# First expert layer computed transposed, in three f16 terms, with weights split by GpSimd

## The chip, the cores and the metric

The kernel runs on one core of one Trainium2 chip. The metric is the device time of that core in microseconds. The inputs lie in the chip's memory when it starts, and the output has to lie there when it ends.

## What is computed

A layer norm of x (2 x 1024 tokens of 128 channels), then two branches of it: causal attention with 16 heads of 64, and a mixture of 64 experts, three per token, at most 64 tokens each. The output is x + attention * silu(experts).

```python
x = L0_attn_x                                    # (2, 1024, 128)
xn = _layernorm(x, axis=-1)
# attention, 16 heads: scores = k q^T, masked, softmax(scores / 8) v, then W_O, summed over heads
s = _L0_attn_ref(xn, W_Q, W_K, W_V, W_O)
# experts: D = 128, H = 512, E = 64, K = 3, C = 64
logits = xf @ gate_w + gate_b
top_l, top_i = jax.lax.top_k(logits, K)
gates = jax.nn.softmax(top_l, axis=-1)
# pos: which place a token has in its expert's buffer; those at C or beyond are dropped
buf = jnp.zeros((E, C, D), x.dtype).at[fe, pos].set(xf[tok], mode='drop')
h = jax.nn.gelu(jnp.einsum('ecd,edh->ech', buf, w1) + b1[:, None, :], approximate=False)
y = jnp.einsum('ech,ehd->ecd', h, w2) + b2[:, None, :]
rows = y[fe, jnp.minimum(pos, C - 1)] * (fg * valid)[:, None]
out = jnp.zeros_like(xf).at[tok].add(rows)
x = x + s * silu(out)
```

## The kernel before

Every engine has its own program, in strict order, and they meet through semaphores. The work is a software pipeline over the 8 pairs of heads: `body(p, kind)` is issued with kind "first" (p = 0), "second" (1), "mid" (2 to 6, a hardware loop), "last" (7) and "end" (a rest of the last pair). One middle iteration starts at 340.1 us of the trace and ends at 418.4; the others of its kind are alike.

**The backbone of an iteration** is 32 steps (ITEMS): two batches, eight row tiles of 128 rows (i = 0 to 7), two heads. In step s TensorE multiplies the scores of item s into `ps_s[s % 2]` (lines 618, 619, and the mask 621), VectorE takes the row minimum (1047), ScalarE the exponential into `probs` (787), and TensorE transposes the probabilities of item s - 2 in blocks of 128 into `ps_t` (633). ScalarE (806) and, for the later row tiles, VectorE (1062) copy them to `probsT`. With i the tiles grow from 128 to 1024 columns. Scores s need the end of exponential s - 2, since they write the same PSUM tile.

**Everything else** is a "misc use", and each takes one of two PSUM banks `ps_m`, in turn. Tables (FIRST, SECOND, MIDDLE, FINAL, line 91 on) say behind which step's transposes a use stands on TensorE; ScalarE and VectorE handle it in the same step, behind their own part of the backbone. A use waits on TensorE until the use two before it has freed the bank. The uses: `q`, `k`, `v` projections (575, 579; the f16 high half of q and k by ScalarE, 754, the low half by VectorE, 922, which then frees the bank), `rsum` (transposed reciprocals of the row sums, 661, copied by 842; 813 widens them first), `pv` (probabilities times values, 682, scaled into z by 1091), `out` (690, added to `s_acc` by 1100), and the experts' four:
- `tok`: the pair's 128 tokens, loaded from `slots_dram`, are transposed (697) and copied to `tokT` by VectorE (1104).
- `up`: tokens stationary (64 columns for each of two experts), 512 hidden channels of w1 moving, in f32 (701). VectorE adds b1, which a DMA has spread over the rows, into `hid` (1108). The hidden layer has tokens on the partitions.
- `hidT`: after the gelu (ScalarE, 872, all five pairs of an iteration in step 2 of the next) four transposes (707), copied by ScalarE (848).
- `down`: eight matmuls (714), b2 added by VectorE (1115), stored to `results_dram`.

Each middle iteration does five pairs of experts: `tok` and `up` of this one's pairs, gelu, `hidT` and `down` of the last one's. Two pairs more are done in the last iteration alone (their gelus in step 9), 32 pairs in all. In step 19 ScalarE (746) and VectorE (928) split the next heads' weights `w_qkv` into f16 halves `w_hl`; both operands of VectorE's lie in SBUF.

**At the end** GpSimd waits for all results to be stored, then issues 48 indirect gathers (551), some 1.3 us apart. VectorE sums three of them for each token (1018, 1021), ScalarE takes the silu, VectorE multiplies and adds x, and SyncE stores. In the loop GpSimd does nothing.

**SyncE** issues the loads: for a pair of experts the tokens, w1 as one DMA and b1 as two, w2 and b2 as two each; for a pair of heads three.

Of the kernel before, what the change touches and what calls it, by code (L numbers as in the profile page):

```python
# [56 lines left out]
HB = HID // P  # L57
EPS = 1e-5
# [20 lines left out]
def chunk_plan():  # L79
# [33 lines left out]
    16: [("out", 0, 0), ("v", 1, 1)], 17: [("rsum", 0, 1)], 18: [("tok", 0)], 19: [("tok", 1), ("up", 0)],  # L113
# [6 lines left out]
    1: [("tok", 5), ("q", 1, 0), ("rsum", 1, 1)], 3: [("tok", 6), ("pv", 1, 1), ("hidT", 0)], 4: [("up", 5)],  # L120
    5: [("hidT", 1)], 6: [("down", 0), ("q", 1, 1), ("k", 1, 0)], 7: [("down", 1), ("hidT", 2), ("hidT", 3)],
    8: [("down", 2), ("hidT", 4)], 9: [("out", 1, 1), ("down", 3), ("up", 6)],
    10: [("down", 4), ("hidT", 5), ("hidT", 6)], 11: [("down", 5), ("down", 6), ("k", 1, 1)], 12: [("v", 1, 0)],
# [20 lines left out]
CHUNKS = len(CHUNK)  # L144
USES = {kind: len(PLAN[kind][1]) for kind in KINDS}
# [7 lines left out]
GELUS = {"mid": {2: range(MID_FFN)}, "last": {2: range(MID_FFN), 9: (5, 6)}}  # L153
# [15 lines left out]
def build(nc, x, wq, wk, wv, wo, gate_w, gate_b, w1, b1, w2, b2, out):  # L169
# [6 lines left out]
    with ExitStack() as ctx:  # L176
# [6 lines left out]
        def sem(name):  # L183
# [39 lines left out]
        w1_sb = sb("w1_sb", [P, 3, 2, HID])  # L223
        b1_sb = sb("b1_sb", [P, 3, HID])
        w2_sb = sb("w2_sb", [P, MID_FFN, 2, HB, D])
        b2_sb = sb("b2_sb", [P, MID_FFN, D])
        tokT = sb("tokT", [P, 2, P])
        hid = sb("hid", [P, MID_FFN, HID])
        hidT = sb("hidT", [P, 2, HB, P])
# [76 lines left out]
        ffn_in = [sem(f"ffn_in{e}") for e in range(MID_FFN)]  # L306
# [30 lines left out]

        def iterations(eng, body):
# [12 lines left out]
        def _(sp):  # L351
# [4 lines left out]
            def load_heads(pair):  # L356
                for i, w in enumerate((wq, wk, wv)):
                    sp.dma_start(w_qkv[:, i, :], w[pair, :, :]).then_inc(w_in, 16)
# [13 lines left out]
            def load_tok(pair, e):  # L372
                sp.dma_start(tok[:, e % 3, :], slots[bass.ds(pair * P, P), :]).then_inc(ffn_in[e], 16)
# [5 lines left out]
            def load_first_layer(pair, e):  # L379
                sp.dma_start(w1_sb[:, e % 3, :, :],  # L380
                             w1[bass.ds(pair * 2, 2), :, :].rearrange("e d h -> d e h")).then_inc(ffn_in[e], 16)
                for i in range(2):
                    sp.dma_start(b1_sb[64 * i:64 * i + 64, e % 3, :],
                                 b1[bass.ds(pair * 2 + i, 1), :].to_broadcast([64, HID])).then_inc(ffn_in[e], 16)

            def load_down(pair, e):
                for i in range(2):
                    sp.dma_start(w2_sb[:, e, i, :, :].rearrange("p a b -> p (a b)"),
                                 w2[bass.ds(pair * 2 + i, 1), :, :].rearrange("e (p t) d -> (e p) (t d)", t=HB)
                                 ).then_inc(down_in[e], 16)  # L390
                    sp.dma_start(b2_sb[64 * i:64 * i + 64, e, :],
                                 b2[bass.ds(pair * 2 + i, 1), :].to_broadcast([64, D])).then_inc(down_in[e], 16)
# [772 lines left out]
```

## Time and profile before

| | before |
|---|---|
| median of 3 runs | 684.41 us (684.33 to 684.69) |
| the profiled execution | 685.96 us |
| its span in the trace | 684.1 us |
| instructions | 15188 |
| TensorE matmul busy | 630.0 us, 92% |
| TensorE weight load busy (beside it) | 407.2 us, 60% |
| VectorE busy | 442.8 us, 65% |
| ScalarE busy | 436.3 us, 64% |
| GpSimd busy | 100.4 us, 15% |
| granted TensorE clock, mean | 0.98 |

The page gives the busy time of each engine, and for every group of instructions the mean time of one. Matmuls are pipelined: the time that one holds TensorE is read from the start of it (or of its group) to the start of what follows, not from its own duration. PE is TensorE, PEld its weight load, DVE VectorE, ACT ScalarE, POOL GpSimd and SP SyncE. L701 is line 701 of the kernel before.

### The profile page before, as it was taken

What the parts mean: (1) busy time and instruction counts of PE and PEld (TensorE: products, weight loads), DVE (VectorE), ACT (ScalarE), POOL (GpSimd) and SP (SyncE); (2) the same over time, 40 slices, a digit from 0 to 9 for tenths busy, and PEclk for the clock granted to TensorE, in tenths of its full rate; (3) what the DMA queues carried; (4) which work ended last, traced back from release to release, by engine and by line L of the source; (5) the groups of instructions that cost most, each with busy time, mean ns of one, the idle gap of its engine ahead of it and who ended that gap; (6) DMA issues with size and microseconds to landing.
All of it is one profiled execution on the core that took longest, in us unless ns stands there. A gap on an engine that the chain in (4) does not pass through costs nothing.

```text
span 684.1 us, 15188 instructions
## 1 busy us (share of the span) xinstructions
PE 630.0 (92%) x4888; PEld 407.2 (60%) x4888; DVE 442.8 (65%) x834; ACT 436.3 (64%) x1032; POOL 100.4 (15%) x113
## 2 busy tenths in 40 slices
PE   4588999799999999999999999999999999998970
PEld 1555565465666666775667656775667656675540
DVE  7689474665747575665846665675846657366773
ACT  3465655664686658775687648865587656876540
POOL 2001777300000000000000000000000000017773
PEclk9989999999999999999999999999999999999995
DMA  3605941231814576057723477056732466226122
GB/s 97 210 2 128 317 104 40 52 105 54 221 39 103 162 194 183 7 138 214 204 80 90 143 190 213 4 142 182 194 123 59 138 195 184 76 74 166 51 63 76
DMA packets 66068, 85.82 MB, mean 125 GB/s; under 512 B 10280, under 2 KB 31164, under 8 KB 66032
## 3 DMA queue, kind: packets, MB, share of 16 engines
q1 hardware_dynamic: 62960, 80.84, 42.4%
q0 software_dynamic: 3072, 4.52, 2.4%
q8 instruction: 20, 0.33, 0.2%
q14 instruction: 16, 0.13, 0.1%
HBM read 53.54 MB, written 8.39 MB: 91 GB/s over the span
## 4 chain that ended last, share of the span: by engine, by line
PE 73%; DVE 9%; POOL 6%; issue 5%; ACT 3%; DMA 1%; SPq 1%; POOLq 0%; DVEq 0%; ACTq 0%
PE ps_m L682 16%; PE ps_t L633 15%; PE ps_s L618 8%; PE ps_s L619 7%; PE ps_m L701 5%; PE ps_m L714 5%; PE ps_m L575 5%; POOL w_sb L551 4%; PE ps_m L690 3%; PE ps_m L707 3%; DVE row_min L1047 3%; PE ps_m L579 2%; POOL b_sb L551 2%; PE ps_m L661 2%; PE ps_s L621 2%
## 5 line engine op out<-in xcount | busy, mean ns | idle before, releaser
L787 ACT ACTIVATE probs<-ps_s,row_min 128x128 f32<-128x128 f32 (+7 forms) x256 | 190.2, 743 | 206.9 <-DVE row_min L1047 203.3
L1047 DVE TENSOR_REDUCE row_min<-ps_s 128x1 f32<-128x128 f32 (+7 forms) x256 | 191.0, 753 | 59.0 <-PE ps_s L621 55.6
L633 PE MATMUL ps_t<-ident,probs 128*128 128x128 f32 x1152 | 177.6, 277 | 10.6 <-DVE probsT L1062 5.9
L633 PEld LDWEIGHTS ps_t<-ident,probs 128*128 128x128 f32 x1152 | 123.7, 141 | 34.8 <-ACT probsT L806 10.2
L618 PE MATMUL ps_s<-q_hl,k_hh 128*128 128x512 f16 (+3 forms) x384 | 126.8, 330 | 13.6 <-ACT probs L787 9.7
L682 PE MATMUL ps_m<-probsT,v_sb 128*64 128x512 f32 (+3 forms) x768 | 130.9, 490 | 0.3 <-ACT probsT L806 0.3
L619 PE MATMUL ps_s<-q_hl,k_ll 128*128 128x512 f16 (+3 forms) x384 | 120.7, 328 | 0.0
L806 ACT ACTIVATE probsT<-ps_t 128x128 f32<-128x128 f32 (+3 forms) x256 | 111.1, 434 | 2.6 <-PE ps_t L633 1.8
L551 POOL DMA_INDIRECT w_sb<-results_dram,from_slot x36 | 36.5, 1014 | 495.0 <-DMA results_dram<-y_sb 484.4
L682 PEld LDWEIGHTS ps_m<-probsT,v_sb 128*64 128x64 f32 x768 | 52.7, 137 | 77.7 <-issue 68.7
L1062 DVE COPY probsT<-ps_t 128x512 f32<-128x512 f32 x128 | 87.3, 682 | 6.2 <-PE ps_t L633 6.2
L922 DVE SCALAR_TENSOR_TENSOR parts<-ps_m,parts 128x512 f16<-128x512 f32 x64 | 42.1, 687 | 57.4 <-ACT parts L754 57.4
L618 PEld LDWEIGHTS ps_s<-q_hl,k_hh 128*128 128x128 f16 x384 | 38.0, 99 | 65.3 <-issue 24.1
L1091 DVE TENSOR_TENSOR z_sb<-ps_m,rec_rows 128x512 f32<-128x512 f32 x32 | 22.0, 688 | 67.5 <-PE ps_m L682 67.4
L621 PE MATMUL ps_s<-mask,ident_b 128*128 128x128 bf16 x256 | 56.3, 220 | 0.0
L542 POOL DMA_INDIRECT slots_dram<-xn,to_slot x48 | 46.9, 977 | 61.8 <-issue 61.8
L575 PE MATMUL ps_m<-xT_hl,w_hl 128*128 128x512 f16 x192 | 52.1, 403 | 1.7 <-DVE parts L922 1.0
L787 ACT ACTIVATION_READ_ACCUMULATOR probs<-ps_s,row_min 128x1 f32 x256 | 50.9, 199 | 0.0
L619 PEld LDWEIGHTS ps_s<-q_hl,k_ll 128*128 128x128 f16 x384 | 37.9, 99 | 20.3 <-issue 0.6
L754 ACT ACTIVATE parts<-ps_m 128x512 f16<-128x512 f32 x64 | 36.2, 603 | 6.1 <-PE ps_m L575 6.0
L690 PE MATMUL ps_m<-w_o,z_sb 128*128 128x128 f32 x256 | 34.3, 278 | 2.7 <-issue 2.7
L690 PEld LDWEIGHTS ps_m<-w_o,z_sb 128*128 128x128 f32 x256 | 30.9, 191 | 7.0 <-DVE tokT L1104 4.1
(94 smaller groups left out, 585.9 us busy)
## 6 DMA issues: line engine op xcount, KB each, us to landing
w_sb<-w_in SPq DMA_DIRECT2D x32, 512.0 KB, 3.6
w_sb<-w_in SPq DMA_DIRECT2D x64, 256.0 KB
q_hl<-parts SPq DMA_DIRECT2D x64, 128.0 KB
k_hh<-parts SPq DMA_DIRECT2D x64, 128.0 KB
k_ll<-parts SPq DMA_DIRECT2D x64, 128.0 KB
b_sb<-b_in SPq DMA_DIRECT2D x64, 128.0 KB, 3.6
slots_dram<-w_sb SPq DMA_DIRECT2D x4, 512.0 KB, 4.1
b_sb<-b_in SPq DMA_DIRECT2D x64, 32.0 KB
```

What stands on the lines that cost most here:

```text
L551: pool.indirect_dma_start(gathered[t // GRP][:, t % GRP, k, :], None, results, bass.IndirectOffsetOnAxis(ap=from_slot[:, n:n + 1], axis=0) ...
L575: last = pe.matmul(ps_m[bank][:, :], w, x[:, at:at + W4], start=(m == 0), stop=(m == 2))
L618: pe.matmul(o, k_hh[b][:, h, rows], q_hl[b][:, h, cols], start=True, stop=False)
L619: last = pe.matmul(o, k_ll[b][:, h, rows], q_hl[b][:, h, cols], start=False, stop=not has_diagonal)
L621: last = pe.matmul(ps_s[t % 2][:, P * i:n], ident_b[:, :], mask[:, :], start=False, stop=True)
L633: last = pe.transpose(ps_t[n % 2][:, P * (j % GRP):P * (j % GRP) + P], probs[:, t % SLOTS, P * j:P * j + P], ident[:, :])
L682: last = pe.matmul(o[DH * h:DH * h + DH, off:W4], v_sb[b][:, j, DH * h:DH * h + DH], probsT[g][:, h, j, off:W4], start=(j == 0), stop=(j = ...
L690: last = pe.matmul(o[:, P * i:P * i + P], z_sb[:, g, P * i:P * i + P], w_o[:, :], start=True, stop=True)
L787: act.activation(probs[:, t % SLOTS, 0:n], ps_s[t % 2][:, 0:n], ACT.Exp, bias=row_min[:, t % 4:t % 4 + 1], scale=-1.0, accum_out=row_sum[: ...
L806: act.activation(probsT[g][:, h, GRP * g:i + 1, P * (i % GRP):P * (i % GRP) + P], ps_t[n % 2][:, 0:P * m].rearrange("p (a b) -> p a b", b= ...
L1047: dve.tensor_reduce(row_min[:, t % 4:t % 4 + 1], ps_s[t % 2][:, 0:P * (i + 1)], AX_X, ALU.min).then_inc(min_ready, 1)
L1062: dve.tensor_copy(probsT[1][:, h, 0:GRP, P * (i % GRP):P * (i % GRP) + P], ps_t[n % 2][:, :].rearrange("p (a b) -> p a b", b=P)).then_inc( ...
```

## The change

- **The first layer is transposed.** Its output now has hidden channels on the partitions: for each of four blocks of 128 channels and each of the two experts, w1's block (128x128) is stationary and the expert's 64 tokens move. In place of f32, three f16 matmuls add up: high weights by high tokens, high by low, low by high. `hid` then is what the second layer takes as its stationary operand, and `hidT` is gone from all tables, on TensorE and on ScalarE. b1 is one value per partition and block, spread by VectorE's operand.
- **The tokens are split.** ScalarE writes the f16 high half of the transposed tokens from PSUM (`tok_high`), VectorE subtracts it and writes the low half, and this frees the bank. An iteration's first two token blocks are one use now, `toks`, with 256 columns and one ScalarE and one VectorE instruction.
- **w1 is split by GpSimd**, a copy and a subtraction of 1024 columns for each pair, 64 instructions between its scatters and its gathers. A split waits until the matmuls of the pair two before it are through.
- **The tables**: MIDDLE and SECOND lose `hidT` and join the two `tok`; the rest keeps its step. FINAL is laid out anew, with the last two `down` in step 10 in place of 11, and their gelus in step 7 in place of 9.
- **Loads are joined**: w1 with b1, w2 with b2 (laid out by the host), and the three head weights: one DMA each.

```diff
 MIDDLE = {
-    1: [("rsum", 1, 1)], 2: [("pv", 1, 1)], 4: [("out", 1, 1), ("hidT", 0)], 5: [("q", 1, 0), ("q", 1, 1)],
-    7: [("down", 0), ("hidT", 1)], 8: [("tok", 0)], 9: [("tok", 1), ("down", 1), ("hidT", 2)],
-    10: [("hidT", 3)], 11: [("k", 1, 0), ("k", 1, 1)], 12: [("down", 2), ("down", 3)],
-    13: [("hidT", 4), ("v", 1, 0)], 14: [("rsum", 0, 0), ("up", 0)], 15: [("pv", 0, 0)],
+    1: [("rsum", 1, 1)], 2: [("pv", 1, 1)], 4: [("out", 1, 1)], 5: [("q", 1, 0), ("q", 1, 1)],
+    7: [("down", 0)], 8: [("toks", 0)], 9: [("down", 1)],
+    11: [("k", 1, 0), ("k", 1, 1)], 12: [("down", 2), ("down", 3)],
+    13: [("v", 1, 0)], 14: [("rsum", 0, 0), ("up", 0)], 15: [("pv", 0, 0)],
     16: [("out", 0, 0), ("v", 1, 1)], 17: [("rsum", 0, 1)], 19: [("tok", 2), ("up", 1)], 20: [("down", 4)],
     21: [("q", 0, 0), ("q", 0, 1)], 23: [("k", 0, 0), ("pv", 0, 1)], 25: [("tok", 3), ("up", 2), ("out", 0, 1)],
     26: [("rsum", 1, 0), ("k", 0, 1)], 27: [("pv", 1, 0)], 28: [("up", 3)], 29: [("tok", 4), ("v", 0, 0)],
...
-GELUS = {"mid": {2: range(MID_FFN)}, "last": {2: range(MID_FFN), 9: (5, 6)}}
+GELUS = {"mid": {2: range(MID_FFN)}, "last": {2: range(MID_FFN), 7: (5, 6)}}
...
+            for u in range(E // 2):
+                e = unit_slot(u)
+                pool.wait_ge(w1_in[e], 16 * (u // MID_FFN + 1))
+                if u >= 2:
+                    p, kind, use = up_use(u - 1 if e == 0 else u - 2)
+                    pool.wait_ge(misc_ready, misc(p, kind, use)[2] + 1)
+                link(2 + u, pool.tensor_copy(w1_hl[:, e % 2, 0, :], w1_sb[:, e % 3, 0:2 * HID]))
+                pool.tensor_tensor(w1_hl[:, e % 2, 1, :], w1_sb[:, e % 3, 0:2 * HID], w1_hl[:, e % 2, 0, :],
+                                   ALU.subtract).then_inc(w1_split, 1)
...
                     if what == "up":
-                        wait_misc_done(pe, p, kind, ("tok", own))
-                        for i in range(2):
-                            last = pe.matmul(o[64 * i:64 * i + 64, :], tokT[:, e % 2, 64 * i:64 * i + 64],
-                                             w1_sb[:, e % 3, i, :], start=True, stop=True)
+                        wait_misc_done(pe, p, kind, tok_use(own))
+                        pe.wait_ge(w1_split, (p - (2 if own >= MID_FFN else 1)) * MID_FFN + own + 1)
+                        for j in range(HB):
+                            for i in range(2):
+                                cols = slice(P * j + 64 * i, P * j + 64 * i + 64)
+                                at = HID * i + P * j
+                                for m, (w, x) in enumerate(((0, 0), (0, 1), (1, 0))):
+                                    last = pe.matmul(o[:, cols], w1_hl[:, e % 2, w, at:at + P],
+                                                     tokT_hl[:, x, e % 2, 64 * i:64 * i + 64],
+                                                     start=(m == 0), stop=(m == 2))
                         return last
-                    if what == "hidT":
-                        pe.wait_ge(gelu_done, (p - 2) * MID_FFN + own + 1)
-                        for j in range(HB):
-                            last = pe.transpose(o[:, P * j:P * j + P],
-                                                hid[:, e, :].rearrange("p (r t) -> p t r", t=HB)[:, j, :], ident[:, :])
-                        return last
...
-                    elif what == "hidT":
-                        e = use[1]
-                        if e >= 2:
-                            wait_misc_ready(act, p, kind, ("down", e - 2))
+                    elif what in ("tok", "toks"):
+                        e, n = use[1] % MID_FFN % 2, 2 if what == "toks" else 1
                         wait_misc_ready(act, p, kind, use)
-                        act.activation(hidT[:, e % 2, :, :].rearrange("p a b -> p (a b)"), ps_m[bank][:, :],
-                                       ACT.Copy).then_inc(misc_done[bank], 1)
+                        act.activation(tokT_hl[:, 0, e:e + n, :].rearrange("p a b -> p (a b)"), ps_m[bank][:, 0:P * n],
+                                       ACT.Copy).then_inc(tok_high, 1)
...
-                    elif what == "tok":
-                        e = use[1] % MID_FFN
-                        wait_misc_ready(dve, p, kind, use)
-                        dve.tensor_copy(tokT[:, e % 2, :], ps_m[bank][:, 0:P]).then_inc(misc_done[bank], 1)
+                    elif what in ("tok", "toks"):
+                        e, n = use[1] % MID_FFN % 2, 2 if what == "toks" else 1
+                        dve.wait_ge(tok_high, 4 * (p - 1) + TOK_ORDER[use] + 1)
+                        dve.tensor_tensor(tokT_hl[:, 1, e:e + n, :].rearrange("p a b -> p (a b)"),
+                                          ps_m[bank][:, 0:P * n],
+                                          tokT_hl[:, 0, e:e + n, :].rearrange("p a b -> p (a b)"),
+                                          ALU.subtract).then_inc(misc_done[bank], 1)
```

VectorE in steps 8 to 10 of a middle iteration, before (1047 is the row minimum, 1104 the copy of the tokens, 1115 the addition of b2):

```order
L1047 TENSOR_REDUCE row_min<-ps_s 128x1
L1068 RECIPROCAL row_rec<-row_sum 128x8
L331 REGISTER_ALU
L1104 COPY tokT<-ps_m 128x128
L1046 REGISTER_ALU
L1047 TENSOR_REDUCE row_min<-ps_s 128x1
L331 REGISTER_ALU
L1104 COPY tokT<-ps_m 128x128
L331 REGISTER_ALU
L1115 TENSOR_TENSOR y_sb<-ps_m,b_sb 128x128
L1046 REGISTER_ALU
L1047 TENSOR_REDUCE row_min<-ps_s 128x1
```

Each of the two copies stands behind the minimum of its step. The same place in the changed kernel (1069 is the row minimum, 1126 the tokens' low half, 1142 the addition of b2):

```order
L1069 TENSOR_REDUCE row_min<-ps_s 128x1
L1090 RECIPROCAL row_rec<-row_sum 128x8
L1125 ISA
L1126 TENSOR_TENSOR tokT_hl<-ps_m,tokT_hl 128x256
L1068 REGISTER_ALU
L1069 TENSOR_REDUCE row_min<-ps_s 128x1
L334 REGISTER_ALU
L1142 TENSOR_TENSOR y_sb<-ps_m,w_sb 128x128
L1068 REGISTER_ALU
L1069 TENSOR_REDUCE row_min<-ps_s 128x1
```

One instruction for both token blocks stands ahead of minimum 9, and it waits for ScalarE's high half. ScalarE in steps 8 and 9 of a middle iteration of the changed kernel (811 is the exponential, 830 the probsT copy, 837 the widened reciprocals, 870 the tokens' high half):

```order
L811 ACTIVATE probs,row_sum<-ps_s,row_min 128x640
L828 REGISTER_ALU
L830 ACTIVATE probsT<-ps_t 128x4x128
L836 ISA
L837 ACTIVATE rec_wide<-row_rec 128x512
L334 REGISTER_ALU
L870 ACTIVATE tokT_hl<-ps_m 128x256
L805 REGISTER_ALU
L811 ACTIVATE probs,row_sum<-ps_s,row_min 128x640
```

The high half stands behind the exponential, the copy and the widening of step 8, and ahead of exponential 9. The hidT copies that stood ahead of exponential 8 and behind the probsT copy of step 9 are gone.

## Rows read from the trace of the kernel before

**Rows 1.** Busy time by stretch, a middle iteration (with the columns' line).

```profile
core 0: us, PE busy (x) PEld busy (x) DVE busy (x) ACT busy (x) POOL busy (x), PEclk, DMA share, GB/s
...
340.10:418.40 78.30, 78.30 (x616) 50.82 (x614) 50.17 (x84) 54.27 (x131) 0.00 (x0) 1.00 0.51 140
```

**Rows 2.** The page's chain of work that ended last, by engine.

```profile
PE 73%; DVE 9%; POOL 6%; issue 5%; ACT 3%; DMA 1%; SPq 1%; POOLq 0%; DVEq 0%; ACTq 0%
```

**Rows 3.** Timeline, step 25 of it: start, duration, engine, line, operation.

```profile
399.16 1.08 PE L701 MATMUL ps_m<-w_sb,tokT 128*64 128x512 f32 x4
...
400.17 1.16 PE L690 MATMUL ps_m<-w_o,z_sb 128*128 128x128 f32 x8
```

**Rows 4.** Timeline of TensorE in the first iteration's routing.

```profile
51.38 0.60 PE L653 MATMUL ps_m<-b_sb,ones_b 128*128 128x64 bf16 x15
51.81 0.81 PE L575 MATMUL ps_m<-xT_hl,w_hl 128*128 128x512 f16 x3
```

**Rows 5.** Timeline of TensorE, step 13: hidden transposes and what follows.

```profile
370.49 0.64 PE L707 MATMUL ps_m<-ident,hid 128*128 128x128 f32 x4
370.97 0.83 PE L579 MATMUL ps_m<-w_hl,xT_hl 128*128 128x128 f16 x12
```

**Rows 6.** Groups by line and form: ScalarE copies of 256 and 128 columns.

```profile
L806 ACT ACTIVATE probsT<-ps_t 128x256 f32<-128x256 f32 x64 | 24.2, 378 | 0.0
...
L806 ACT ACTIVATE probsT<-ps_t 128x128 f32<-128x128 f32 x64 | 17.3, 271 | 0.0
```

**Rows 7.** Waits: who, for whom, us in total, times, longest.

```profile
PEld ps_m L690 <- DVE tokT L1104: 4.1, 5, 0.8
```

**Rows 8.** Timeline of ScalarE, step 25.

```profile
400.32 0.79 ACT L787 ACTIVATE probs<-ps_s,row_min 128x640 f32<-128x640 f32 x1
...
401.09 0.60 ACT L806 ACTIVATE probsT<-ps_t 128x512 f32<-128x512 f32 x1
```

**Rows 9.** Timeline, steps 8 to 11.

```profile
358.66 0.82 ACT L787 ACTIVATE probs<-ps_s,row_min 128x640 f32<-128x640 f32 x1
...
358.89 0.82 DVE L1047 TENSOR_REDUCE row_min<-ps_s 128x1 f32<-128x640 f32 x1
...
359.90 0.67 ACT L813 ACTIVATE rec_wide<-row_rec 128x512 f32<-128x512 f32 x1
...
360.42 0.84 ACT L787 ACTIVATE probs<-ps_s,row_min 128x640 f32<-128x640 f32 x1
...
362.69 0.38 PE L618 MATMUL ps_s<-q_hl,k_hh 128*128 128x512 f16 x1
```

**Rows 10.** Timeline, steps 21 to 23.

```profile
389.48 1.29 DVE L922 SCALAR_TENSOR_TENSOR parts<-ps_m,parts 128x512 f16<-128x512 f32 x2 [1.50 <-ACT parts L754]
...
391.12 5.81 PE L682 MATMUL ps_m<-probsT,v_sb 128*64 128x512 f32 x32
```

**Rows 11.** Timeline, second iteration, steps 18 and 19.

```profile
147.79 1.08 PE L701 MATMUL ps_m<-w_sb,tokT 128*64 128x512 f32 x4
...
147.95 0.27 ACT L806 ACTIVATE probsT<-ps_t 128x128 f32<-128x128 f32 x1
```

**Rows 12.** Timeline, last iteration, steps 9 to 12.

```profile
601.13 1.28 ACT L872 ACT_TABLE_LOAD   x1
...
604.89 0.90 ACT L787 ACTIVATE probs<-ps_s,row_min 128x768 f32<-128x768 f32 x1
...
605.44 0.38 PE L618 MATMUL ps_s<-q_hl,k_hh 128*128 128x512 f16 x1
...
606.79 1.97 PE L714 MATMUL ps_m<-w_sb,hidT 128*64 128x128 f32 x32
...
611.63 1.04 POOL L551 DMA_INDIRECT w_sb<-results_dram,from_slot  x1 [484.36 <-DMA results_dram<-y_sb]
```

**Rows 13.** Groups by line and form: GpSimd's writes of 1024 and 2048 columns.

```profile
L532 POOL MEMSET w_sb<- 128x1024 f32 x1 | 0.9, 942 | 0.0
...
L535 POOL MEMSET s_acc<- 128x2048 f32 x1 | 1.8, 1807 | 12.8 <-DVE xn L915 12.8
```

**Rows 14.** Timeline of TensorE, step 30: up 4.

```profile
413.81 1.08 PE L701 MATMUL ps_m<-w_sb,tokT 128*64 128x512 f32 x4
```

More of the change, by code:

```diff
@@ L119 @@
 FINAL = {
[L120 to L123, printed above, removed]
+    1: [("toks", 5), ("q", 1, 0), ("rsum", 1, 1)], 3: [("pv", 1, 1), ("down", 0)], 4: [("up", 5), ("down", 1)],
+    5: [("up", 6)], 6: [("down", 2), ("q", 1, 1), ("k", 1, 0)], 7: [("down", 3)], 8: [("down", 4)],
+    9: [("out", 1, 1)], 10: [("down", 5), ("down", 6)], 11: [("k", 1, 1)], 12: [("v", 1, 0)],
     14: [("rsum", 0, 0)], 15: [("pv", 0, 0)], 19: [("rsum", 0, 1)], 21: [("v", 1, 1)], 23: [("pv", 0, 1)],
@@ L144 @@
 CHUNKS = len(CHUNK)
+TOK_ORDER = {("toks", 0): 0, ("tok", 2): 1, ("tok", 3): 2, ("tok", 4): 3, ("toks", 5): 0}
 USES = {kind: len(PLAN[kind][1]) for kind in KINDS}
@@ L336, in wait_misc_done, with tok_use, unit_slot, up_use @@
             eng.wait_ge(misc_done[bank], before + 1)
+        def tok_use(own):
+            first = own - own % MID_FFN
+            return ("toks", first) if own - first < 2 else ("tok", own)
+        def unit_slot(u):
+            return u % MID_FFN
+        def up_use(u):
+            p = min(1 + u // MID_FFN, LAST)
+            kind = "second" if p == 1 else "mid" if p < LAST else "last"
+            return p, kind, ("up", u % MID_FFN if kind != "last" else u - MID_FFN * (LAST - 2))
         def iterations(eng, body):
@@ L704, in misc_use @@
-                    if what == "hidT":
-                        pe.wait_ge(gelu_done, (p - 2) * MID_FFN + own + 1)
-                        for j in range(HB):
-                            last = pe.transpose(o[:, P * j:P * j + P],
-                                                hid[:, e, :].rearrange("p (r t) -> p t r", t=HB)[:, j, :], ident[:, :])
-                        return last
-                    wait_misc_done(pe, p, kind, ("hidT", own))
-                    pe.wait_ge(down_in[e], 64 * (p - 1) if own < MID_FFN else 64 * p)
+                    if what in ("tok", "toks"):
+                        for n in range(2 if what == "toks" else 1):
+                            pe.wait_ge(tok_in[e + n], 16 * p)
+                            last = pe.transpose(o[:, P * n:P * n + P], tok[:, (e + n) % 3, :], ident[:, :])
+                        return last
@@ L712, in misc_use @@
+                    pe.wait_ge(gelu_done, (p - 2) * MID_FFN + own + 1)
+                    pe.wait_ge(down_in[e], 16 * (p - 1) if own < MID_FFN else 16 * p)
                     for j in range(HB):
                         for i in range(2):
[L714 to L715 removed]
+                            at = P * j + 64 * i
+                            last = pe.matmul(o[64 * i:64 * i + 64, 0:D], hid[:, e, at:at + 64],
+                                             w2_sb[:, e, HID * i + D * j:HID * i + D * j + D],
+                                             start=(j == 0), stop=(j == HB - 1))
```

93 lines of the change are left out of this document (45 added, 48 removed).

## The prediction

> **What bounds the kernel now.** I read the span cut into stretches first. In a middle iteration of the pair loop, which lasts 78.3 us and runs five times, TensorE is busy for all of it, VectorE for 50 us and ScalarE for 54 us [rows 1]. The chain of work that ended last agrees: 73% of it is TensorE [rows 2]. So whatever leaves TensorE's queue is a gain, unless TensorE then waits. VectorE and ScalarE have room on average, but they work strictly in order, so I next read the timeline around each place that the change touches.
>
> **What leaves TensorE.** Three things change in it, 32 times (once for each pair of experts).
> - The first layer: four records of 512 columns, two at a time. From the start of such a group to the start of what follows it is 1.01 us (399.16 to 400.17) [rows 3]. It becomes 24 matmuls of 64 columns in f16 with 128x128 weights. The nearest row is the routing's: 15 bf16 matmuls of exactly that shape from 51.38 to 51.81, so 28.7 ns each [rows 4], and 24 make 0.69 us. Gain 0.32 us, 10 us in all. Bound from the other side by the 128-column f16 matmuls (12 in 0.83 us, 69 ns each) [rows 5] it would be 1.66 us and a loss of 0.65; I take the routing's row, which has the same shape and an equally wide type.
> - The transposes of the gelu's output: gone. Where nothing waits, such a group holds TensorE for 0.48 us (370.49 to 370.97) [rows 5]. 32 of them are 15.4 us.
> - The transposes of the tokens stay as many; only their places differ (two go together as "toks").
>
> TensorE's own sum is so 4.0 us less per middle iteration and 25.6 us less in all. That is the whole saving only if nobody else is late.
>
> **What is added.** A token block is now freed in two steps: ScalarE writes the f16 high part, then VectorE subtracts it and frees the PSUM bank. Before, one VectorE copy did it. ScalarE's step costs 0.27 us for 128 columns and 0.38 us for 256 [rows 6], and for VectorE's subtraction of the same columns I take 0.3 and 0.4 us, an estimate from those two. Both engines have these microseconds. What costs is the place: ScalarE reaches it only behind the exponential and the probsT copy of the same step, and VectorE stands still meanwhile, with the next row minimum behind it in its queue. I follow one middle iteration.
>
> *Step 25 (tok 3, up 2, out(0,1)).* The out matmuls take the bank that tok 3 holds. Already before, TensorE's weight load waits there for VectorE's tokT copy, 0.8 us at most, in five iterations [rows 7]. After: ScalarE begins exponential 25 at 400.32 and its copy at 401.09 [rows 8]; none of this moves, since it hangs on the end of the pv matmuls ahead. 0.5 us later, at 401.6, comes the high part (0.27), at 401.9 VectorE's subtraction (0.3), and out starts at 402.3 instead of 400.17 [rows 3]. That is +2.15 us on TensorE. Minimum 26 moves by as much, so everything behind keeps its distance and TensorE does not make it up.
>
> *Steps 4 to 13 (four of the five hidden transposes were here).* The toks pair stands in step 8. Exponential 8 cannot start earlier than now (358.66, just behind its minimum); behind it are a copy and the widening at 359.90 [rows 9], a little earlier without the hidT copy. Then the high part from 360.25 to 360.65, VectorE's low part to 361.1, and only then minimum 9, which before ran at 358.89. Exponential 9 starts at 362.0 instead of 360.42. Scores 11 need its end, 362.9, and before they stood at 362.69 [rows 9]. So the time of the removed transposes there is waited away: TensorE would have been there over 1 us earlier. Exponential 10 and the probsT copies are late by about 0.6 us too, which adds some 0.3 us until the fifth transposition (0.48 us, step 13) is taken out. Net for steps 4 to 13: about 0 instead of -2.4.
>
> *Steps 14 to 24.* Up 0 and up 1 give 0.64 us, but pv(0,1) starts 0.35 us behind the last low half of q, 389.48 plus 1.29 us [rows 10], and that chain goes over VectorE, held some 0.3 us by tok 2's new pair of steps. Net 0.
>
> *Steps 26 to 31.* Up 3 gives 0.32, up 4 some 0.2, since it now waits for tok 4's low part.
>
> Sum of a middle iteration: 0 + 0 + 2.15 - 0.5 = +1.7 us, five times +8.5.
>
> **The second iteration.** Up 0 stands one step behind its tokens, at 147.79, when ScalarE is still about to copy (147.95) [rows 11]. Behind that copy the two new steps end at about 149.0: +1.2 us, less 0.3. Two more such meetings (tok 2 in step 20, tok 3 in step 25) cost 1 us each at least, and the ups give back 1.3. Bounds +1 and +4, I take +3.
>
> **The last iteration.** What counts here is the last down matmul, from which the results go out and GpSimd's gathers begin at 611.63 [rows 12]; behind it nothing changes. Step 11's scores and transposes (605.44 to 606.79, 1.35 us) now stand behind it, seven transposes (3.4 us) are gone, two ups give 0.6: -5.4. Against it the two late gelus with their table loads, 3.8 us of ScalarE (601.13 to 604.89) [rows 12], move from step 9 to step 7, in front of exponential 8, and TensorE, which reaches scores 10 in the meantime, waits some 2 us for exponential 8 (an estimate: ScalarE comes out of the block 1.4 us after the down matmuls of step 8, plus the 0.8 us of the exponential). Net -3.5.
>
> **The rest.** The split of w1 lies on GpSimd, idle in the loop. No row has it; writing 1024 columns took 0.94 us and 2048 took 1.81 us [rows 13], so I bound its two instructions by 1.9 and 3.6 us. The tightest one is released by up 2 (399.16) and needed by up 4 (413.81) [rows 3, 14], 14 us later: no cost. The joined loads take work only from queues that nobody waits for; 0, at most -0.5 us at the start.
>
> Sum: 8.5 + 3 - 3.5 = +8.0 us. The profiled execution took 685.96 us with a span of 684.1; the median of the runs is 684.41, 1.5 below it. On the median: 692.4 us. The hand-worked waits may each be off by 0.3 us, which makes 688 to 697.
>
> **The rivals.**
> A, *the waits are covered* (faster): ScalarE takes the high part in time and TensorE keeps its 25.6 us, with 1.35 more from step 11 and the 2 us for the gelus against it: 684.4 - 25.6 - 1.35 + 2 = 659. For it: ScalarE is idle 24 us of each iteration [rows 1]. Against: the idle time lies under the pv matmuls, not in steps 8 and 25. It decides where the waits of a middle iteration, 5.7 us by my working, fall under 4.0.
> B, *the waits are there but about a third smaller*: the middle iterations come out even, and with +1 and -3.5 around them it is about 682 (672 to 688).
> C, *GpSimd holds up VectorE*. In step 19 VectorE splits w_qkv, reading two operands from SBUF, 1.7 us behind up 1, whose end releases GpSimd's next split. If the two engines exclude each other, VectorE waits for the rest of the split, 0.2 to 1.9 us by rows 13; with 1.5 us, on the chain to pv(0,1), six iterations make 9 us: 701.
> The Trainium skill ("SBUF — State Buffer", Who interferes with whom) states just that: a VectorE instruction with two SBUF inputs contends with a GpSimd instruction that reads SBUF, and the second one blocks until the first ends. No row of before has the two side by side, so the trace neither bears it out nor speaks against it.
> D, *it doesn't do what it says*: GpSimd's splits are slow enough, over 14 us, to hold the ups. Nothing near it in rows 13; under 0.02.
>
> **Chances.** My working 0.42, C 0.25, B 0.18, A 0.13, the rest 0.02. Within 0.2% (1.4 us) of 684.4, about what a measurement of this kernel can tell from no change, lies part of B: 0.05. Of B some 0.09 is faster and 0.04 slower. Faster 0.22, same 0.05, slower 0.73. The range leaves out A and the ends: 676 to 704.
>
> **What would show it.** Middle iterations of about 80 us with TensorE idle some 2 us each before the out matmuls of step 25 and the scores of step 11, released by tokT_hl and by probs; 24 first-layer matmuls in 0.7 us; gathers starting 3.5 us earlier after the last iteration's start. Rival A would show a period of 74.3 us, C would show VectorE held for over 1 us at the w_hl split of line 950. I am wrong if ScalarE is not where I put it in steps 8 and 25.

## The result, and the profile after

The changed kernel takes 711.33 us in the median (707.76 to 711.99), the kernel before 684.38: a ratio of 1.038, with a 95% interval of 1.035 to 1.042. It is slower, as forecast, but by 27 us, not 8.

The page of the changed kernel: its span, busy times and the shares of the chain that ended last.

```profile
span 710.2 us, 15837 instructions
...
PE 614.4 (87%) x5400; PEld 412.2 (58%) x5400; DVE 447.5 (63%) x827; ACT 427.0 (60%) x1025; POOL 202.3 (28%) x177
...
PE 45%; DVE 20%; issue 14%; ACT 11%; POOL 6%; DMA 1%; SPq 1%; ACTq 1%; POOLq 0%; DVEq 0%
```

TensorE's share of the chain falls from 73% [rows 2] to 45%, and VectorE's and ScalarE's together rise from 12% to 31%: TensorE now waits for them. The stretches show how much. Busy us and instructions by engine, then granted clock, DMA share and GB/s; the first row is middle iteration 1, the second 4, the third the last iteration from its pv(1,1) to the first gather, and the last two are the end of step 25 and step 26, in middle iterations 2 and 3:

```profile
190.16:273.95 83.79, 76.31 (x694) 51.91 (x693) 51.10 (x84) 52.85 (x129) 16.81 (x11) 0.98 0.40 116
...
440.11:522.36 82.25, 74.76 (x695) 50.84 (x694) 51.11 (x84) 52.86 (x129) 16.20 (x11) 1.00 0.40 118
...
606.70:637.57 30.87, 28.14 (x271) 19.13 (x271) 13.48 (x26) 20.41 (x43) 0.75 (x1) 0.89 0.18 57
333.00:341.00 8.00, 6.16 (x35) 4.73 (x35) 3.47 (x6) 3.70 (x10) 2.83 (x2) 0.79 0.00 0
417.00:425.00 8.00, 6.26 (x45) 4.27 (x47) 4.34 (x7) 3.50 (x9) 2.73 (x2) 1.00 0.00 0
```

A middle iteration lasts 82.25 us, and TensorE works for 74.76 of them. Before, both were 78.3 [rows 1]. So TensorE did shed 3.5 us, and gained 7.5 us of waiting. In middle iterations 1 and 2 the period is 83.8 and 83.9: there the granted clock falls from its upper level (2.4 GHz, 1.00) to a mean of 0.79 over step 25's end and step 26, so part of it ran at 1.2 GHz. Those two are 1.5 and 1.7 us longer for it. From pv(1,1) to pv(1,1) the two traces differ by 2.9 us in the second iteration, 5.5 and 5.6 in middle iterations 1 and 2, 3.9, 4.0 and 4.4 in the others; in the last, up to the first gather, by -0.8. With 0.5 ahead and 0.1 behind, that is the 26.1 us between the spans.

The waits of TensorE: for whom, us in total, times, longest.

```profile
PE ps_t L653 <- ACT probsT L830: 15.4, 21, 1.7
PE ps_s L638 <- ACT probs L811: 14.5, 15, 2.7
PE ps_m L710 <- DVE tokT_hl L1126: 11.5, 5, 2.3
...
PE ps_m L595 <- DVE w_hl L950: 4.3, 5, 0.9
PE ps_m L737 <- DVE tokT_hl L1126: 2.9, 5, 0.6
```

L710 is "out", L737 "down", L595 the q and k projections; L1126 is VectorE's subtraction that frees the token bank. Step 25 of middle iteration 4, timeline of all engines (start, duration, engine and line; in brackets how long the engine had stood idle, and for what):

```profile
497.73 0.27 PE L718 MATMUL ps_m<-ident,tok 128*128 128x128 f32 x1
497.83 0.86 PE L728 MATMUL ps_m<-tokT_hl,w_hl 128*128 128x64 f16 x24
...
498.56 0.63 ACT L837 ACTIVATE rec_wide<-row_rec 128x512 f32<-128x512 f32 x1
...
499.08 0.80 ACT L811 ACTIVATE probs<-ps_s,row_min 128x640 f32<-128x640 f32 x1
...
499.85 0.60 ACT L830 ACTIVATE probsT<-ps_t 128x512 f32<-128x512 f32 x1
499.95 2.13 POOL L563 TENSOR_TENSOR w_hl<-w_sb,w_hl 128x1024 f16<-128x1024 f32 x1
500.33 0.29 ACT L870 ACTIVATE tokT_hl<-ps_m 128x128 f16<-128x128 f32 x1
500.65 0.29 DVE L1126 TENSOR_TENSOR tokT_hl<-ps_m,tokT_hl 128x128 f16<-128x128 f32 x1 [2.35 <-ACT tokT_hl L870]
...
501.00 1.16 PE L710 MATMUL ps_m<-w_o,z_sb 128*128 128x128 f32 x8 [2.30 <-DVE tokT_hl L1126]
```

The transposition is done at 498.0. ScalarE reaches the block at 500.33, behind a widening, an exponential and a copy, and VectorE stands still for 2.35 us meanwhile. The exponential is 9.19 us behind the start of pv(0,1), before it was 9.20 [rows 8, 10], and out(0,1) is 11.11 behind it in place of 9.05 [rows 3, 10]. In step 8 it is the same with the pair. TensorE's wait, 1.73 us, stands ahead of the last transposition before scores 11, and its releaser is ScalarE's probsT copy, not the exponential that the forecast named:

```profile
457.36 0.42 DVE L1126 TENSOR_TENSOR tokT_hl<-ps_m,tokT_hl 128x256 f16<-128x256 f32 x1 [2.12 <-ACT tokT_hl L870]
...
459.98 0.33 PE L653 MATMUL ps_t<-ident,probs 128*128 128x128 f32 x1 [1.73 <-ACT probsT L830]
```

Step 19 of middle iteration 3, GpSimd's split of w1 beside VectorE's split of w_qkv:

```profile
399.67 1.04 POOL L562 CAST w_hl<-w_sb 128x1024 f16<-128x1024 f32 x1 [6.71 <-PE ps_m L728]
...
400.79 2.13 POOL L563 TENSOR_TENSOR w_hl<-w_sb,w_hl 128x1024 f16<-128x1024 f32 x1
400.98 2.35 DVE L950 TENSOR_TENSOR w_hl<-w_qkv,w_hl 128x384 f16<-128x384 f32 x1
...
403.38 0.82 PE L595 MATMUL ps_m<-xT_hl,w_hl 128*128 128x512 f16 x3 [0.87 <-DVE w_hl L950]
```

L950 took 0.56 us before. Now it begins 0.19 us behind GpSimd's subtraction and ends 0.41 us after it, 2.35 us long. That is rival C, as the Trainium skill ("SBUF — State Buffer", Who interferes with whom) has it: the second one blocks until the first has ended.

### The profile page after: what moved, and what is told of

The parts are those of the page before. It is cut to its first block, busy times and chain, and to the rows that moved or that the text cites. A ratio compares the mean times of both kernels' runs of the same rounds, so it can differ in the third digit from the quotient of the medians.

```text
span 710.2 us, 15837 instructions
## 1 busy us (share of the span) xinstructions
PE 614.4 (87%) x5400; PEld 412.2 (58%) x5400; DVE 447.5 (63%) x827; ACT 427.0 (60%) x1025; POOL 202.3 (28%) x177
## 4 chain that ended last, share of the span: by engine, by line
PE 45%; DVE 20%; issue 14%; ACT 11%; POOL 6%; DMA 1%; SPq 1%; ACTq 1%; POOLq 0%; DVEq 0%
PE ps_m L702 15%; DVE row_min L1069 9%; PE ps_t L653 8%; PE ps_s L638 4%; POOL w_sb L571 4%; ACT probs L811 4%; PE ps_s L639 4%; PE ps_m L710 3%; ACT probsT L830 3%; DVE parts L944 2%; PE ps_m L737 2%; ACT parts L778 2%; POOL w_hl L571 2%; PE ps_m L599 2%; PE ps_m L681 2%
## 5 line engine op out<-in xcount | busy, mean ns | idle before, releaser
L653 PE MATMUL ps_t<-ident,probs 128*128 128x128 f32 x1152 | 180.5, 279 | 23.8 <-ACT probsT L830 15.4
L562 POOL CAST w_hl<-w_sb 128x1024 f16<-128x1024 f32 x32 | 33.3, 1039 | 375.7 <-PE ps_m L728 261.8
L639 PE MATMUL ps_s<-q_hl,k_ll 128*128 128x512 f16 (+3 forms) x384 | 122.3, 332 | 0.0
L563 POOL TENSOR_TENSOR w_hl<-w_sb,w_hl 128x1024 f16<-128x1024 f32 x32 | 68.4, 2139 | 2.6
L595 PE MATMUL ps_m<-xT_hl,w_hl 128*128 128x512 f16 x192 | 52.7, 406 | 9.2 <-DVE w_hl L950 4.3
L811 ACT ACTIVATION_READ_ACCUMULATOR probs<-ps_s,row_min 128x1 f32 x256 | 50.4, 197 | 0.0
L710 PE MATMUL ps_m<-w_o,z_sb 128*128 128x128 f32 x256 | 35.9, 286 | 12.4 <-DVE tokT_hl L1126 11.5
```

The costliest lines, as they stand in the source:

```text
L563: pool.tensor_tensor(w1_hl[:, e % 2, 1, :], w1_sb[:, e % 3, 0:2 * HID], w1_hl[:, e % 2, 0, :], ALU.subtract).then_inc(w1_split, 1)
L639: last = pe.matmul(o, k_ll[b][:, h, rows], q_hl[b][:, h, cols], start=False, stop=not has_diagonal)
L653: last = pe.transpose(ps_t[n % 2][:, P * (j % GRP):P * (j % GRP) + P], probs[:, t % SLOTS, P * j:P * j + P], ident[:, :])
L710: last = pe.matmul(o[:, P * i:P * i + P], z_sb[:, g, P * i:P * i + P], w_o[:, :], start=True, stop=True)
L811: act.activation(probs[:, t % SLOTS, 0:n], ps_s[t % 2][:, 0:n], ACT.Exp, bias=row_min[:, t % 4:t % 4 + 1], scale=-1.0, accum_out=row_sum[: ...
```

## The experiments

Two causes are on the table. **S**: the token block's way over ScalarE, which keeps VectorE, the bank and TensorE waiting. **P**: GpSimd's split holding up VectorE's. The question is what each is worth. The table gives medians, the ratio to the kernel before with its 95% interval, and two distances of the middle iterations: from pv(1,1) to pv(0,1), and from there to the next pv(1,1) (in brackets where the granted clock fell in the kernel's trace, and in how many of five).

| kernel | us | ratio | to pv(0,1) | to pv(1,1) |
|---|---|---|---|---|
| before | 684.4 | | 47.7 | 30.6 |
| after | 711.3 | 1.038 (1.035 to 1.042) | 49.8 | 32.5 (34.1, 2) |
| e1: w_hl split in step 18 | 722.1 | 1.053 (1.051 to 1.056) | (52.0, 5) | 32.5 (34.1, 2) |
| e2: tok 3 in step 24 | 701.7 | 1.023 (1.022 to 1.025) | 49.8 | 31.2 |
| e3: both | 706.2 | 1.032 (1.029 to 1.034) | 50.4 (53.3, 1) | 31.2 |
| e4: before + GpSimd copies first | 685.2 | 1.000 (0.999 to 1.001) | 47.7 | 30.6 |
| e5: GpSimd held for w_hl | 706.0 | 1.030 (1.028 to 1.032) | 48.2 | 32.5 (34.1, 4) |
| e6: VectorE alone for the tokens | 672.6 | 0.981 (0.980 to 0.982) | 46.0 | 30.0 |
| e7: e2 and e5 | 694.5 | 1.014 (1.013 to 1.016) | 48.2 | 31.2 |
| e8: e6 and e5 | 671.4 | 0.980 (0.979 to 0.982) | 46.0 | 30.0 |
| e9: e6, last iteration's downs spread | 671.1 | 0.980 (0.978 to 0.981) | 46.0 | 30.0 |
| e10: before + joined loads | 685.3 | 1.001 (1.000 to 1.002) | 47.7 | 30.6 |
| e11: before + GpSimd subtractions | 685.9 | 1.001 (1.000 to 1.002) | 47.8 | 30.6 |
| e12: before + the link | 726.4 | 1.061 (1.059 to 1.063) | 51.3 (53.6, 3) | 32.9 |

### Moving the collision away, and moving token block 3

e1 (e3 has the edits of e1 and e2 together; e2 also moves tok 3 of the second iteration):

```diff
-SPLIT_STEP = 19
+SPLIT_STEP = 18
```

> The changed kernel with the split of w_qkv into w_hl one step earlier (step 18 in place of 19), so that VectorE's subtraction ends before up 1 releases GpSimd's split of the next unit. Theory P (VectorE's subtraction stands still beside GpSimd's two operations): L950 returns from 2.35 us to 0.56 us, TensorE's 0.87 us wait for w_hl before q goes, pv(0,1) comes 2.0 us sooner in each of the 5 middle iterations and the second one, about 12 us in all: 699 us (697 to 702; 695 if the clock in middle iterations 1 and 2 stays up too). Rival T (the 2.0 us come from the token copies of step 19 in their new form, and w_hl is only late beside them): L950 is short but the time stays at 710 to 712 us.

Both theories missed: 11 us slower. L950 still met GpSimd, now its copy (1.33 us). VectorE stood 1.2 us for ScalarE's part of w_hl, and everything behind, tok 2's subtraction with it, came late. TensorE's wait for down 4's bank:

```profile
PE ps_m L737 <- DVE tokT_hl L1126: 14.1, 5, 2.8
```

The granted clock fell behind that wait in each of the five middle iterations; in e3, which has the same wait, in one. The same stretch in the third of them, e1 and then e3 (columns as above; the clock is the third value from the end):

```profile
403.00:409.00 6.00, 3.49 (x23) 2.52 (x24) 3.21 (x7) 2.00 (x8) 2.57 (x2) 0.72 0.25 74
```

```profile
396.00:402.00 6.00, 3.95 (x34) 2.62 (x35) 3.03 (x8) 3.58 (x12) 2.19 (x1) 1.00 0.34 97
```

With the clock up, e3's pv(0,1) comes at 50.4, so of e1's 52.0 the clock makes 1.6 us, 8 us in five, and the lateness itself 0.6, 3 us in five. A GpSimd instruction with one SBUF input holds VectorE's too, and e1 says nothing on what P is worth.

e2:

```diff
-    21: [("q", 0, 0), ("q", 0, 1)], 23: [("k", 0, 0), ("pv", 0, 1)], 25: [("tok", 3), ("up", 2), ("out", 0, 1)],
+    21: [("q", 0, 0), ("q", 0, 1)], 23: [("k", 0, 0), ("pv", 0, 1)], 24: [("tok", 3)], 25: [("up", 2), ("out", 0, 1)],
```

> The changed kernel with the transposition of token block 3 one step earlier (step 24 in place of 25) in the middle and second iterations; the order of the uses and their banks stay. Theory S (ScalarE's f16 copy stands behind exponentials and holds VectorE's subtraction, and so the bank that out(0,1) takes): the 2.3 us wait of out(0,1) for tokT_hl goes, 2.1 us in each of 5 iterations, and with it the fall of the granted clock in middle iterations 1 and 2 (3.3 us): 697 us (695 to 701). If the fall of the clock has another cause it stays and the time is 701. Rival M (the wait only moves: TensorE then waits at step 24 or 26 for the same copies): 709 to 712 us.

As S said but for the size: 9.7 us. The block of step 24 still comes behind exponential 24, a copy and a widening, and out(0,1) waits 1.04 us, not 0. The clock fell in none of the five middle iterations.

> Both moves together: w_hl split at step 18, token block 3 at step 24. If both causes are real and add, 711.3 - 12 - 10.5 - 3.3 = 685.5 us (683 to 689), that is the time of the kernel before; if one wait covers the other (the late w_hl is what brings out(0,1) behind the copies), 691 to 697 us; if neither is the cause, 709 to 712 us.

None of the three: 706.2, which is e2 with 4.5 of the 10.8 us that e1 lost. The clock fell in one middle iteration where e1 has five.

### GpSimd alone

e5, and the same edit on e2 (e7):

```diff
                     pool.wait_ge(misc_ready, misc(p, kind, use)[2] + 1)
+                    if e == 3:
+                        pool.wait_ge(w_split, p + 2)
```

> The changed kernel in which GpSimd, before it splits the fourth unit of an iteration, also waits until VectorE has made w_hl; nothing else is moved. The earlier run that put the split of w_qkv one step forward ended 11 us later: VectorE stood 1.2 us for ScalarE there and still met GpSimd (1.32 us), so it did not take the collision away. This one does. Theory P: L950 is back at 0.56 us, its 0.87 us wait on TensorE goes, pv(0,1) comes 1.8 to 2.0 us sooner after pv(1,1) (47.8 in place of 49.78), 6 times: 699 to 701 us, less if the clock stays up. Rival Q (VectorE at step 19 is late for another reason, the wait for ScalarE's token copy, and GpSimd only fills that time): pv(0,1) at 49 or more after pv(1,1), 706 to 711 us.

> Token block 3 at step 24 (701.7 us by itself) and GpSimd held until w_hl is made. Theory P: the two gains add, 701.7 - 6 x 1.9 = 690 us (688 to 692). If TensorE's time between steps 19 and 25 is bounded by something else once w_hl is early, 695 to 701 us.

L950 is back at 0.55 us, and pv(0,1) comes 1.6 us sooner, five times. In the second iteration nothing changes: the instruction takes 0.94 us there in both. 1.6 us is P's price beside the link, and it adds to e2's gain: e7's 48.2 and 31.2 us are e5's first and e2's second half. Over all it is 5.4 us in e5, where the clock fell in four middle iterations in place of two, and 7.1 us in e7.

e4 and e11 add GpSimd work, which nobody uses, to the kernel before:

```diff
+                pool.wait_ge(misc_ready, misc(p, kind, use)[2] + 1)
+                wide = ident[:, :].unsqueeze(1).to_broadcast([P, 4, P])
+                for n in range(3):
+                    link(3 * (u - 2) + n + 2, pool.tensor_tensor(idle_hl[:, :, :], wide, idle_hl[:, :, :], ALU.subtract))
```

(e4: two copies, then two subtractions.)

> The kernel before with nothing but GpSimd work added: after each first-layer use GpSimd makes two copies and two subtractions of 512 columns into a scratch tile that nobody reads, about as long as the new split (some 3.2 us a unit), released by the same uses as the split of the changed kernel. Theory P: L928's w_hl split stretches from 0.56 to over 2 us in each iteration and the kernel goes from 684.4 to 690 to 697 us although no result depends on GpSimd. Rival T (GpSimd's work is harmless): 684 to 685 us, L928 at 0.56 us.

> The kernel before with GpSimd work added again, now three subtractions of 512 columns (1.16 us each) after each first-layer use. With copies first, VectorE's w_hl split fell between two of GpSimd's copies and stayed at 0.56 us (GpSimd's copy took 0.27 us longer instead), and the time did not move. Now the split, 0.53 us behind the start of a 1.16 us subtraction, should meet it. Theory P (each holds the other up, whichever is second): L938 or so stretches to about 1.0 us in the middle iterations; whether the time moves depends on what has slack at step 20: 684.5 to 688 us. Rival (only the changed kernel's own tiles collide): 0.56 us and 684 to 685 us.

In e4 VectorE was not held, so it gives no price. Its split falls on the seam between two copies of GpSimd's; here the second copy is the one that waits, and the two take 1.56 us in place of the 1.29 of a group without it:

```profile
383.96 1.56 POOL L555 CAST idle_hl<-ident 128x512 f16<-128x512 f32 x2 [6.43 <-PE ps_m L714]
...
384.49 0.56 DVE L941 TENSOR_TENSOR w_hl<-w_qkv,w_hl 128x384 f16<-128x384 f32 x1
```

In e11 it meets a subtraction, and ends 0.4 us after that, as in the changed kernel:

```profile
384.75 3.82 POOL L556 TENSOR_TENSOR idle_hl<-ident,idle_hl 128x512 f16<-128x512 f32 x3 [6.56 <-PE ps_m L713]
385.26 1.06 DVE L940 TENSOR_TENSOR w_hl<-w_qkv,w_hl 128x384 f16<-128x384 f32 x1
```

VectorE is held 0.5 us, and the kernel moves by 0.08 us an iteration: before the change, that much was covered. A hold of 1.8 us, as in the changed kernel, was not tried there.

### The link over ScalarE

e6, and with e5's edit e8:

```diff
-                        act.activation(tokT_hl[:, 0, e:e + n, :].rearrange("p a b -> p (a b)"), ps_m[bank][:, 0:P * n],
-                                       ACT.Copy).then_inc(tok_high, 1)
...
+                        dve.tensor_copy(tokT_hl[:, 0, e:e + n, :].rearrange("p a b -> p (a b)"),
+                                        ps_m[bank][:, 0:P * n]).then_inc(tok_high, 1)
```

> The changed kernel with both parts of the token blocks made by VectorE (the f16 copy, then the subtraction), none by ScalarE. VectorE does 0.2 to 0.4 us more for each block, and stands for ScalarE no longer (39.6 us in all before). Theory S (the link over ScalarE is what makes out(0,1) late and what costs at step 8): TensorE's waits for tokT_hl (11.5 + 2.9 + 1.3 us) fall to under 3 us and the time to 697 to 702 us. Rival B (VectorE bounds those steps, and its added copies cost what the wait did): 707 to 712 us. Since L950 comes about 0.7 us sooner here, it may meet GpSimd's copy in place of its subtraction and be held less (1.3 us): 2 to 5 us more gain.

> VectorE makes both parts of the token blocks, and GpSimd is held until w_hl is made. If both causes add: 711.3 - 11.4 - 10 - 3 (clock) = 687 us (684 to 690), below it if step 8 gains too. If the work added to VectorE costs what the link did: 696 to 700 us.

672.6 us, 38.7 below the changed kernel and 1.9% below the kernel before: far more than S had said. Step 25 in the timeline of e6, then a middle iteration by stretch:

```profile
467.60 0.27 PE L718 MATMUL ps_m<-ident,tok 128*128 128x128 f32 x1
...
468.10 0.28 DVE L1121 CAST tokT_hl<-ps_m 128x128 f16<-128x128 f32 x1
468.42 0.29 DVE L1124 TENSOR_TENSOR tokT_hl<-ps_m,tokT_hl 128x128 f16<-128x128 f32 x1
...
468.76 1.16 PE L710 MATMUL ps_m<-w_o,z_sb 128*128 128x128 f32 x8 [0.19 <-DVE tokT_hl L1124]
```

```profile
413.75:489.77 76.02, 74.57 (x695) 50.97 (x694) 50.87 (x88) 52.01 (x125) 16.16 (x11) 1.00 0.44 129
```

VectorE does 0.3 us more for a block and takes it 0.2 us behind the transposition, not 2.3. TensorE waits 1.5 us an iteration in place of 7.5. Of the 39.4 us between the two spans, 6.2 lie in each of five middle iterations (82.25 to 76.02), 3.2 in the clock, which no longer falls in any of them, and 4.1 in the second iteration; 1.1 of these are the clock again, which fell there in the trace of the changed kernel (and of the kernel before), and not in e6's. P went with it: VectorE, no longer late, reaches L945 (L950 of the changed kernel) 0.75 us behind the start of GpSimd's copy, not 1.31, so it waits for the end of the copy and not for the subtraction. It takes 0.70 us in the middle iterations, not 2.35. That is why e8 has nothing left to take away: 671.4, with intervals that overlap. At these tables, P's 1.6 us an iteration were a consequence of S, not a second cause beside it.

e12 adds only the link to the kernel before. ScalarE copies each block into a scratch tile that nobody reads, and VectorE's own copy waits for that:

```diff
+                    elif what == "tok":
+                        wait_misc_ready(act, p, kind, use)
+                        act.activation(tok_f16[:, use[1] % MID_FFN % 2, :], ps_m[bank][:, 0:P], ACT.Copy
+                                       ).then_inc(tok_high, 1)
...
-                        wait_misc_ready(dve, p, kind, use)
+                        dve.wait_ge(tok_high, MID_FFN * (p - 1) + e + 1)
```

> The kernel before with nothing but the link added: ScalarE copies each token block from its bank into an f16 scratch tile that nobody reads, and VectorE makes its own copy (tokT) only after that. Theory S (VectorE standing for ScalarE, and the bank that comes free late, are what the change lost its gain to): the loss appears in the old kernel too, 5 blocks an iteration, out(0,1) 2 us late and 1 to 3 us at steps 8, 9, 19 and 20: 3 to 6 us in each of 5 middle iterations, 700 to 715 us. Rival (the link is harmless without the pair of blocks, the shorter first layer and GpSimd's split): 684 to 690 us.

726.4 us, 41.3 above the kernel before, over the range that S gave. Waits of TensorE and of VectorE there:

```profile
PE ps_m L692 <- DVE tokT L1110: 9.9, 5, 2.0
PE ps_m L709 <- DVE tokT L1110: 9.5, 6, 1.6
...
PE ps_m L716 <- DVE tokT L1110: 8.5, 5, 1.7
```

```profile
DVE tokT L1110 <- ACT tok_f L847: 54.9, 32, 6.6
```

The link by itself, with neither the new first layer nor GpSimd's split, does the damage: put in, it costs 41 us; taken out, it gives 39. Both hold the clock's part: in e12 it fell in three middle iterations, between the waits of L716 and L709 or in the second of them, and cost 2.3 us each time. The two are not mirror images either, as e12 has five single blocks an iteration and no pair. ScalarE's added copies are 9.2 us of its time in all (32 of 0.29 us); a run with them but without VectorE's wait was not made, but even end to end they could not make 41.

### The last iteration, and the loads

e9, on e6:

```diff
-    5: [("up", 6)], 6: [("down", 2), ("q", 1, 1), ("k", 1, 0)], 7: [("down", 3)], 8: [("down", 4)],
-    9: [("out", 1, 1)], 10: [("down", 5), ("down", 6)], 11: [("k", 1, 1)], 12: [("v", 1, 0)],
+    5: [("up", 6)], 6: [("q", 1, 1), ("k", 1, 0)], 7: [("down", 2)], 8: [("down", 3)],
+    9: [("out", 1, 1), ("down", 4)], 10: [("down", 5), ("down", 6)], 11: [("k", 1, 1)], 12: [("v", 1, 0)],
```

> VectorE makes both parts of the token blocks (672.6 us by itself), and in the last iteration down 2, 3 and 4 come one step later each (7, 8 and 9), so that TensorE has them to do while ScalarE loads its table and makes the two gelus of step 7. In that kernel TensorE stood 1.79 us for exp 8 and 0.94 us for step 8's copy there, and downs 5 and 6 then ran at a lower granted clock (3.20 us in place of 1.97). If this block is why the last iteration gave 1.3 us in place of the 5.4 us of TensorE's own saving, 1.1 to 2.2 us of the wait and the 1.2 us of the clock go: 669 to 670.5 us. If the gelus only push the wait to the next step: 672 to 673 us.

In the changed kernel itself the stretch reads so (timeline; scores 10 wait for exponential 8, behind the gelus, then a transposition; then come downs 5 and 6):

```profile
628.34 0.39 PE L638 MATMUL ps_s<-q_hl,k_hh 128*128 128x512 f16 x1 [1.79 <-ACT probs L811]
...
630.60 0.47 PE L653 MATMUL ps_t<-ident,probs 128*128 128x128 f32 x1 [0.94 <-ACT probsT L830]
631.01 3.68 PE L737 MATMUL ps_m<-w_sb,hid 128*64 128x128 f32 x32
```

In the timeline of e9:

```profile
589.09 0.39 PE L638 MATMUL ps_s<-q_hl,k_hh 128*128 128x512 f16 x1 [0.72 <-ACT probs L811]
...
591.36 0.33 PE L653 MATMUL ps_t<-ident,probs 128*128 128x128 f32 x1 [0.94 <-ACT probsT L830]
591.62 1.97 PE L737 MATMUL ps_m<-w_sb,hid 128*64 128x128 f32 x32
```

With down 4 behind the gelus the wait shrinks by 1.07 us and the 32 down matmuls take 1.97 us, as before the change (3.20 in e6, 3.68 in the changed kernel). The second is not the edit's doing as far as is shown: e7 has both long waits and its matmuls take 1.97 us too, as they do in e3, while in the six other traces with these waits the clock fell. In the timeline of e7:

```profile
609.92 0.39 PE L640 MATMUL ps_s<-q_hl,k_hh 128*128 128x512 f16 x1 [1.79 <-ACT probs L813]
...
612.19 0.33 PE L655 MATMUL ps_t<-ident,probs 128*128 128x128 f32 x1 [0.94 <-ACT probsT L832]
612.45 1.97 PE L739 MATMUL ps_m<-w_sb,hid 128*64 128x128 f32 x32
```

From pv(1,1) to the first gather it is 28.7 us in e9 in place of 30.4, and 29.2 in e7: with the clock up in both, the moved downs give some 0.4 us. The median is 1.4 us lower than e6's, less than expected; by its interval it can't be told from e6's.

> The kernel before with joined loads alone: W_Q, W_K and W_V in one load a pair, and the second layer's weights and bias of a pair in one in place of four (the first layer's stay as they were). If loads bound nothing (the prediction's value): 684 to 685.5 us. If fewer, larger loads are worth something by themselves: under 683.5. If they land later than the four small ones and are waited for: over 686.5 us.

The loads that e10 joins bound nothing: 1.001, with an interval of 1.000 to 1.002. The join of w1 with b1 was not tried by itself.

## Why the prediction was wrong

The direction came out as worked, and so did the link at step 25 and in steps 4 to 13. One step failed, two were too kind, and one effect was missing.

- **TensorE's own sum** was predicted at -4.0 us a middle iteration. Its busy time fell by 3.5 (78.3 to 74.8), by 3.7 in e6. The 24 small matmuls take 0.70 us from start to start (predicted 0.69).
- **Step 25**, +2.15: measured +2.06.
- **Steps 4 to 13**, 0: pv(0,0) starts 33.3 us behind pv(1,1) in both. e6 shows what the link ate there: 31.8.
- **Steps 14 to 24, "Net 0", is the step that failed**: +2.0 (from pv(0,0) to pv(0,1) 14.4 became 16.4), 10 us in five. The forecast let tok 2's pair hold VectorE some 0.3 us and put nothing for GpSimd. e5 puts 1.6 of the 2.0 on L950 beside GpSimd. I had that mechanism as rival C with a chance of 0.25, and its price (1.5 us) was nearly right; with it the forecast would have been 701, still 10 short. What I missed is that my own working of the link makes it likelier: VectorE stands 1.2 us for tok 2's high half in step 19, which is just what puts L950 next to GpSimd's long subtraction. In e6, without that wait, VectorE's split comes 0.6 us earlier against GpSimd's and gets through nearly undisturbed.
- **Steps 26 to 31**, -0.5: measured -0.15. A transposition waits 0.34 us for ScalarE's copy there, and VectorE 1.0 us for tok 4.
- **The second iteration**, +3: measured +2.9, but right in sum only. Up 0 waits 1.34 us (+1.2 forecast), q waits 1.3 for tok 2, and from pv(0,1) to pv(1,0), where tok 3 stands, it is 1.0 more. L950 meets the end of GpSimd's copy there too and takes 0.94 us, which e5 leaves as it is.
- **The last iteration**, -3.5, was mis-sized: -0.8. The wait for exponential 8 was 1.79 us (some 2 estimated), but I left out the 0.94 us behind it and 1.7 us for downs 5 and 6 at the lower clock (3.68 against 1.97 us), which fell there in six of the eight traces with these waits. Also its rsum waits 0.56 us for the pair of step 1.
- **The clock** was in no term: 1.5 and 1.7 us in middle iterations 1 and 2.
- **GpSimd's split** took 1.04 + 2.13 = 3.2 us, inside my bounds, and TensorE's list of waits has none for it. **The joined loads**: 0 (e10, for those of the second layer and the heads).

The span is 18.1 us longer than forecast: 10.0 from the failed step, 3.2 from the clock, 2.7 from the last iteration, 1.8 from steps 26 to 31; the small terms left add up to 0.4.

Rival A had the right sign for the version without the link, but not its size: even there TensorE's saving of 3.7 us an iteration gives 2.3, since 1.5 us of waits take the place of the rest.

## What to carry to other kernels

Ask of every step that is put between a producer and the release of its buffer where in the helping engine's queue it will stand, not how long it runs: 25 ScalarE instructions of 0.3 to 0.4 us cost 39 us of 711, because two engines and a PSUM bank stood idle behind them. Let the engine that frees the bank do both parts if it has the time. And when a wait makes an engine late, look again at what it now runs beside: two rivals can be one. Before you price the difference of two runs, look at the granted clock in both: of e1's 11 us, 8 were the clock.

## What the runs showed of the hardware

- VectorE's subtraction with two SBUF operands and GpSimd's copy or subtraction exclude each other, both ways. VectorE second: 0.56 us becomes 2.35, 1.33, 1.06 or 0.70, ending 0.4 us after GpSimd. GpSimd second: its 2.13 us subtraction took 2.31 in e1. VectorE's L1126, with one operand in PSUM, takes its 0.29 us beside GpSimd's subtraction too (500.65 in the changed kernel).
- In the middle iterations the granted clock fell only where TensorE stood long, and not each time. At a wait of 2.8 us it fell in all five iterations of e1 and in one of e3; at one of 2.3 us in two of five (the changed kernel, e1) and four of five (e5); in the second of two waits of 1.7 and 1.6 us in three of five (e12). It fell at none of the single waits of 2.0 us (e12), nor at those of 1.73 us and less. In the second iteration it fell behind a wait of 1.6 us in two of 14 traces (the kernels before and after). In the last it fell in the second of two waits of 1.79 and 0.94 us in six of eight traces, and not at 0.72 and 0.94 (e9, one trace). A fall in a middle iteration cost 1.5 to 2.9 us. What decides in which of like iterations it falls was not tried.
